# Expert up products of two pairs in one block of 64-feature products, and the first two transposes side by side: an eight-core vision tower kernel

## The chip, the cores and the metric

The kernel runs on the eight cores of one Trainium2 chip. Each core has four of the 32 images (64 tokens) and all the weights, and no core speaks to another. The metric is device time in microseconds (us) of the slowest core.

## What is computed

A patch embedding (768 to 192 features), four Mamba layers each with a layer norm and a residual, a layer norm, then a mixture of eight experts, and a last layer norm. The change lies in the experts alone. The reference, cut to them:

```
router_logits = jnp.einsum('th,eh->te', xf, Wr)
topk_vals, topk_idx = jax.lax.top_k(router_logits, TOP_K)
routing_weights = jax.nn.softmax(topk_vals, axis=-1)
h = jnp.einsum('th,efh->etf', xf, Wi) + bi[:, None, :]
h = jax.nn.gelu(h, approximate=False)
expert_out = jnp.einsum('etf,ehf->eth', h, Wo) + bo[:, None, :]
...
out = jnp.einsum('tk,tkh->th', routing_weights, gathered)
```

There are 8 experts, 192 features in, 768 hidden features, 2 experts for each token. All is float32.

## The kernel before

It is written engine by engine, each engine's instructions in an order written out by hand, with semaphores between the engines. All eight experts are computed for all 64 tokens, and a gate that is zero for the experts not chosen weighs the hidden features. The experts go in four pairs, p = 0 to 3; the two experts of a pair (o = 0, 1) fill the upper and the lower 64 partitions of a tile. Each pair's 768 hidden features go in two halves of 384.

Steps of a pair, with their lines:

- `up_rest` (TensorE, L604): the last 64 of the 192 input features. Four products of 64 rows by 64 columns of the array, one for each expert and half, each with 384 columns streamed. They begin the sums in the PSUM banks `up_bank[p % 2]`: pairs 0 and 2 use `psC`, pairs 1 and 3 use `psB`.
- `up_main` (TensorE, L609): the first 128 features, 128 rows by 64 columns, two products for each half; they end the sums and count up `up_mm`.
- `bias` (VectorE, L1000): adds the bias and takes the sum out of PSUM; counts up `biased`.
- `gelu` (ScalarE, L789); counts up `gelu_done`.
- `gated_hidden` (VectorE, L1042): times the gate, into `hgw`; counts up `gated`.
- `transposes` (TensorE, L620): three 128x128 transposes for each half, the first half into `psX2`, the second into `psZ`. They wait for `gated` of that half.
- `hidden_copy` (ScalarE L797 for the first half, VectorE L1049 for the second): takes the transposes out of PSUM.
- `down_proj` (TensorE, L629): twelve products for each half, 128 rows by 64 columns, 192 columns streamed, all summed in `psY`.

A float32 product is two records of TensorE in the trace, one for each pass; a transpose is one. Products of different experts or halves lie in different parts of the array and run side by side.

TensorE runs its list strictly in order. In VectorE's list the bias of pair 0's first half stands ahead of the steps that build the gate (L1025 to L1031), and for pair p from 1 on the order is bias, bias, copy of pair p - 1, gated, gated. Before it, TensorE has the router's products (L593, L594); behind pair 0 and 1's products it has one transpose of the gate (L650). Weights come over the SP queue and are waited for with `ld_exp[p]`. TensorE's order:

```
up_proj(0)
up_proj(1)
... gate transpose (L650)
halves(transposes, 0)
up_proj(2)
halves(transposes, 1)
halves(down_proj, 0)
up_proj(3)
halves(transposes, 2)
```

Of the kernel before, what the change touches and what calls it, by code (L numbers as in the profile page):

```python
# [93 lines left out]
def tower_program(nc, patches, tok_w, tok_b, in_w, xp_w, dt_w, out_w, lngb, gtok, smalls, a_log,  # L94
# [8 lines left out]
    with ctx:  # L103
# [6 lines left out]
        def sem(name):  # L110
            return ctx.enter_context(nc.semaphore(name))
# [149 lines left out]
        ld_exp = [sem(f"ld_exp{p}") for p in range(PAIRS)]  # L261
# [32 lines left out]
        up_mm, biased, gelu_done, gated, tr_mm = sem("up_mm"), sem("biased"), sem("gelu_done"), sem("gated"), sem("tr_mm")  # L294
# [3 lines left out]
        LDLAY, LDFFN, LDEXP = 16 * 3, 16 * 7, 16 * 10  # L298
# [6 lines left out]
        with nc.Block() as block:  # L305
# [49 lines left out]
            def _(pe):  # L355
# [237 lines left out]
                pe.matmul(psO[:, 256:256 + E], hT[:, 0, :], wra_sb[:, :], start=True, stop=False)  # L593
                pe.matmul(psO[:, 256:256 + E], hT[0:DB, 1, :], wrb_sb[:, :], start=False, stop=True).then_inc(logit_mm, 1)  # L594

                def up_rest(p):

                    pe.wait_ge(ld_exp[p], LDEXP)
                    if p >= 2:
                        pe.wait_ge(biased, 2 * (p - 2) + 2)  # L600
                    for o in range(2):
                        for half in range(2):
                            rows = slice(half * DB, (half + 1) * DB)
                            pe.matmul(up_bank[p % 2][half][o * NTOK:(o + 1) * NTOK, 0:HALF], hT[rows, 1, 0:NTOK],  # L604
                                      wib_sb[rows, 2 * p + o, :], start=True, stop=False, skip_group_check=True)
# [30 lines left out]
                    pe.wait_ge(gateT_done, 1)  # L636
                    pe.matmul(psO[0:NTOK, 0:D], gateT[:, :], bo_sb[:, :], start=True, stop=False)

                def up_proj(p):
                    up_rest(p)  # L640
                    halves(up_main, p)

                def halves(step, p):
                    step(p, 0)
                    step(p, 1)

                up_proj(0)
                up_proj(1)
                pe.wait_ge(gate_done, 1)
                pe.transpose(psO[0:E, 320:320 + NTOK], gate[0:NTOK, :], ident[0:NTOK, 0:NTOK]).then_inc(gateT_mm, 1)  # L650
                halves(transposes, 0)
                up_proj(2)
                halves(transposes, 1)
                halves(down_proj, 0)
                up_proj(3)
                halves(transposes, 2)
                halves(down_proj, 1)
                halves(transposes, 3)
# [548 lines left out]
```

## Time and profile before

| what | value |
|---|---|
| median of three runs | 131.34 us (131.09 to 131.76) |
| the profiled execution, its own time | 130.95 us |
| its span, slowest core (core 1) | 129.2 us |
| spans of the eight cores | 128.0 to 129.2 us |
| TensorE (PE) busy | 117.8 us, 91% of the span |
| VectorE (DVE) busy | 82.3 us, 64% |
| ScalarE (ACT) busy | 65.7 us, 51% |
| GpSimd (POOL) busy | 50.3 us, 39% |

The profile is of one execution, of its slowest core. PE is TensorE's products, PEld its weight loads, which lie beside products. 1.75 us of the execution's own time lie outside the span. Times of a row are us from the span's start. The names that the trace gives to tiles: `dtA` is `hgw`, `dA` is `hg`, `hs` is `hgT`, `psX` is `psX2`.

### The profile page before, as it was taken

To read this page: it belongs to the slowest core of one execution; us is meant where nothing else is said; L and a number is where in the kernel's file an instruction comes from. 1 tells how busy PE (TensorE), PEld (TensorE's weight loads), DVE (VectorE), ACT (ScalarE), POOL (GpSimd) and SP (SyncE) were. 2 spreads that over 40 slices of the span, in tenths; PEclk is the share of its full clock that TensorE was granted. 3 is DMA by queue.
4 is the path that set the end of the run, shared out by engine and by line. 5 is a ranking of instruction groups with operands and counts; after the bars stand their busy time and mean duration, and the time that the engine had idled before them with its cause. 6 is when DMAs were issued, how large, how long until landed. Compare 5 with 4: busy or idle time off the path is not lost.

```text
span 129.2 us, 2645 instructions; the slowest of 8 cores (128.0 to 129.2 us)
## 1 busy us (share of the span) xinstructions
PE 117.8 (91%) x926; PEld 85.0 (66%) x926; DVE 82.3 (64%) x222; ACT 65.7 (51%) x188; POOL 50.3 (39%) x79
## 2 busy tenths in 40 slices
PE   6999998998999899899989989988999999999970
PEld 2369776875877687587768748766975434647840
DVE  6626479964737996473799747379975578825121
ACT  3004889703686980368698036859801265508101
POOL 4001589920158992014799302479930000000000
PEclk9999999999999999999999999999999999999999
DMA  2994998000059299999999999980000000000000
GB/s 77 218 205 91 274 275 193 11 3 0 0 138 223 47 238 212 251 288 295 289 266 289 272 256 243 262 218 10 3 0 5 0 0 0 0 5 0 0 0 15
DMA packets 8068, 16.70 MB, mean 129 GB/s; under 512 B 1948, under 2 KB 4440, under 8 KB 8056
## 3 DMA queue, kind: packets, MB, share of 16 engines
q1 hardware_dynamic: 7256, 16.22, 49.7%
q10 hardware_dynamic: 800, 0.32, 1.4%
q8 instruction: 7, 0.11, 0.4%
q14 instruction: 5, 0.04, 0.1%
HBM read 16.49 MB, written 0.05 MB: 128 GB/s over the span
## 4 chain that ended last, share of the span: by engine, by line
PE 78%; DVE 8%; ACT 8%; issue 5%
PE psY L489 18%; PE psY L537 7%; PE psY L629 6%; ACT dA L706 5%; PE psZ L373 4%; PE psO L499 4%; PE psC L373 3%; DVE hs L879 3%; PE psX L409 3%; PE psX L454 2%; PE psC L609 2%; PE psB L609 2%; PE psZ L454 2%; PE psO L363 2%; PE psX L425 2%
## 5 line engine op out<-in xcount | busy, mean ns | idle before, releaser
L489 PE MATMUL psY<-hs,ident 128*128 128x192 f32 x128 | 24.1, 339 | 0.1
L489 PEld LDWEIGHTS psY<-hs,ident 128*128 128x128 f32 x128 | 20.4, 189 | 3.1 <-DVE hs L900 1.2
L706 ACT ACTIVATE dA<-dt,na_sb 128x60 f32<-128x60 f32 x72 | 18.2, 335 | 4.3 <-DVE dt L857 4.3
L1110 POOL TENSOR_TENSOR hs<-hs,Cb 128x384 f32<-128x384 f32 x20 | 19.5, 995 | 0.0
L1101 POOL TENSOR_TENSOR dtA<-dt,na_sb 128x384 f32<-128x384 f32 x20 | 16.6, 851 | 1.7 <-POOL BCs L1084 1.7
L537 PE MATMUL psY<-zeros 128*128 128x512 bf16 x41 | 12.9, 454 | 1.0 <-DVE zeros L936 1.0
L712 ACT ACTIVATE dA<-dtA 128x360 f32<-128x360 f32 x20 | 9.1, 497 | 2.3 <-POOL dtA L1101 2.3
L735 ACT ACTIVATE lnv<-mv,veps_col 64x1 f32<-64x1 f32 x4 | 1.2, 295 | 17.2 <-DVE mv L913 17.2
L1119 POOL TENSOR_TENSOR xTb<-xT,lngb_sb 96x128 f32<-96x128 f32 x4 | 1.6, 395 | 18.3 <-DVE xT L934 18.3
L629 PE MATMUL psY<-wo_sb,hs 128*64 128x192 f32 x96 | 8.5, 329 | 0.0
L537 PEld LDWEIGHTS psY<-zeros 128*128 128x128 bf16 x41 | 4.3, 113 | 5.9 <-issue 3.0
L879 DVE TENSOR_TENSOR_SCAN hs<-dA,psX 128x384 f32<-128x384 f32 x8 | 7.6, 950 | 0.5
L629 PEld LDWEIGHTS psY<-wo_sb,hs 128*64 128x64 f32 x96 | 6.6, 137 | 1.3 <-issue 0.5
L454 PE MATMUL psB<-Bd,uT 64*128 64x128 f32 x48 | 7.5, 289 | 0.0
L879 DVE TENSOR_TENSOR_SCAN hs<-dA,psZ 128x384 f32<-128x384 f32 x8 | 7.4, 928 | 0.0
L789 ACT ACTIVATE dA<-hb 128x384 f32<-128x384 f32 x8 | 4.1, 521 | 6.4 <-DVE hb L1000 6.2
L743 ACT ACTIVATE lnv<-mv,eps_col 64x1 f32<-64x1 f32 x2 | 0.6, 294 | 10.8 <-DVE mv L913 10.8
L1127 POOL TENSOR_TENSOR xd<-xc,sm_sb 128x192 f32<-128x192 f32 x4 | 2.0, 511 | 10.3 <-ACT xc L679 10.3
L373 PE MATMUL psZ<-xT,inw_sb 96*128 96x128 f32 x48 | 6.0, 275 | 0.0
L499 PE MATMUL psO<-outw_sb,yg 128*64 128x192 f32 x24 | 4.7, 333 | 1.4 <-DVE yg L908 1.4
L454 PEld LDWEIGHTS psB<-Bd,uT 64*128 64x128 f32 x48 | 5.9, 187 | 0.0
L454 PE MATMUL psX<-Bd,uT 64*128 64x128 f32 x24 | 3.6, 284 | 2.4 <-DVE hs L879 2.4
(181 smaller groups left out, 252.6 us busy)
## 6 DMA issues: line engine op xcount, KB each, us to landing
wo_sb<-in_wo_dram SPq DMA_DIRECT2D x8, 576.0 KB, 15.5
wia_sb<-in_wi_dram SPq DMA_DIRECT2D x8, 288.0 KB, 13.7
inw_sb<-in_in_w_dram SPq DMA_DIRECT2D x3, 576.0 KB, 7.1
bi_sb<-in_bi_dram SPq DMA_DIRECT2D x2, 768.0 KB
wib_sb<-in_wi_dram SPq DMA_DIRECT2D x16, 96.0 KB, 14.1
outw_sb<-in_out_w_dram SPq DMA_DIRECT2D x4, 288.0 KB, 4.2
xpw_sb<-in_xp_w_dram SPq DMA_DIRECT2D x4, 192.0 KB
wia_sb<-in_wi_dram SPq DMA_DIRECT2D x8, 96.0 KB, 13.7
```

What stands on the lines that cost most here:

```text
L373: return pe.matmul(dst, inw_sb[:, l % 2, k, e * 128:(e + 1) * 128], xT[:, l, k, :], start=(k == 0), stop=(k == 1))
L454: mm = pe.matmul(by_state(dBu(i), i)[:, c, :, :], uT[rows, c, :], Bd[rows, 2 * j:2 * j + 2, :], start=True, stop=True, skip_group_check=True)
L489: mm = pe.matmul(y_in, ident[:, :], by_state(unit(hs, i), i)[:, :, n, :], start=False, stop=last, skip_group_check=True)
L499: mm = pe.matmul(psO[0:NTOK, 0:D], yg[:, c, :], outw_sb[:, l, c, :], start=(c == 0), stop=(c == C - 1))
L537: pe.matmul(bank[:, :], zeros[:, :], zeros[:, 0:1].to_broadcast([128, 512]), start=True, stop=True)
L609: mm = pe.matmul(up_bank[p % 2][half][o * NTOK:(o + 1) * NTOK, 0:HALF], hT[:, 0, 0:NTOK], wia_sb[:, 2 * p + o, half * HALF:(half + 1) * HA ...
L629: mm = pe.matmul(down[o * NTOK:(o + 1) * NTOK, :], hgT[:, p % 2, f, o * NTOK:(o + 1) * NTOK], wo_sb[:, 2 * p + o, f, :], start=(p == 0 and ...
L706: a = act.activation(seqs(by_state(unit(dA, i), i)[:, c, n, :])[:, :, 1:T], seqs(dt[:, c, :])[:, :, 1:T], ACT.Exp, scale=na_sb[:, l, c, U0 ...
L712: act.activation(seqs(unit(dA, i))[:, :, 1:T], seqs(unit(dtA, i))[:, :, 1:T], ACT.Exp).then_inc(dA_done, 1)
L879: dve.tensor_tensor_scan(unit(hs, i), unit(dA, i), dBu(i), 0.0, ALU.mult, ALU.add).then_inc(scan_done, 1)
L1101: pool.tensor_tensor(by_state(unit(dtA, i), i), dt[:, :, :].unsqueeze(2).to_broadcast([128, C, n, NTOK]), na_sb[:, l, :, n0:n0 + n].unsque ...
L1110: pool.tensor_tensor(by_state(unit(hs, i), i), by_state(unit(hs, i), i), Cb[:, U0[i]:U0[i] + n, :].unsqueeze(1).to_broadcast([128, C, n, N ...
```

## The change

`up_rest` loses its waits to a new `up_rests(p)`, which waits for the weights and the banks of pairs p and p + 1 and then issues the 64-row products of both. TensorE's order then has `up_rests(0)` ahead of both main products of pairs 0 and 1, both pairs' transposes 0 and 1 ahead of `up_rests(2)`, and pair 0's down products between the main products of pairs 2 and 3. The lists of the other engines stay as they are.

```
+def up_rests(p):
+    for q in (p, p + 1):
+        pe.wait_ge(ld_exp[q], LDEXP)
+        if q >= 2:
+            pe.wait_ge(biased, 2 * (q - 2) + 2)
+    up_rest(p)
+    up_rest(p + 1)
 def up_rest(p):
-    pe.wait_ge(ld_exp[p], LDEXP)
-    if p >= 2:
-        pe.wait_ge(biased, 2 * (p - 2) + 2)
...
-def up_proj(p):
-    up_rest(p)
-    halves(up_main, p)
...
-up_proj(0)
-up_proj(1)
+up_rests(0)
+halves(up_main, 0)
+halves(up_main, 1)
 pe.wait_ge(gate_done, 1)
 pe.transpose(psO[0:E, 320:320 + NTOK], gate[0:NTOK, :], ident[0:NTOK, 0:NTOK]).then_inc(gateT_mm, 1)
 halves(transposes, 0)
-up_proj(2)
 halves(transposes, 1)
+up_rests(2)
+halves(up_main, 2)
 halves(down_proj, 0)
-up_proj(3)
+halves(up_main, 3)
 halves(transposes, 2)
```

## Rows read from the trace of the kernel before

**Rows 1.** Page, part 4: shares of the chain that ended last, by engine.

```profile
PE 78%; DVE 8%; ACT 8%; issue 5%
```

**Rows 2.** Timeline of TensorE, experts: start, us, engine, line, tile, shape, count.

```profile
103.50 0.88 PE L604 MATMUL psC<-wib_sb,hT 64*64 64x384 f32 x8
104.30 1.51 PE L609 MATMUL psC<-wia_sb,hT 128*64 128x384 f32 x8
105.74 0.88 PE L604 MATMUL psB<-wib_sb,hT 64*64 64x384 f32 x8
...
107.99 0.22 PE L650 MATMUL psO<-ident,gate 64*8 64x64 f32 x1
108.14 0.55 PE L620 MATMUL psX<-ident,dtA 128*128 128x128 f32 x3
108.52 0.49 PE L620 MATMUL psZ<-ident,dtA 128*128 128x128 f32 x3
108.94 0.88 PE L604 MATMUL psC<-wib_sb,hT 64*64 64x384 f32 x8
...
111.19 0.55 PE L620 MATMUL psX<-ident,dtA 128*128 128x128 f32 x3
...
111.99 2.17 PE L629 MATMUL psY<-wo_sb,hs 128*64 128x192 f32 x24
114.09 0.88 PE L604 MATMUL psB<-wib_sb,hT 64*64 64x384 f32 x8
...
116.34 0.55 PE L620 MATMUL psX<-ident,dtA 128*128 128x128 f32 x3
```

**Rows 3.** Timeline of TensorE in narrow stretches: single passes of these blocks.

```profile
103.87 0.50 PE L604 MATMUL psC<-wib_sb,hT 64*64 64x384 f32 x4
...
104.68 0.49 PE L609 MATMUL psC<-wia_sb,hT 128*64 128x384 f32 x2
...
105.00 0.49 PE L609 MATMUL psC<-wia_sb,hT 128*64 128x384 f32 x2
...
105.32 0.49 PE L609 MATMUL psC<-wia_sb,hT 128*64 128x384 f32 x2
...
113.83 0.33 PE L629 MATMUL psY<-wo_sb,hs 128*64 128x192 f32 x2
```

**Rows 4.** Timeline of VectorE, experts; in brackets idle before and what ended it.

```profile
105.22 0.56 DVE L1000 TENSOR_TENSOR hb<-psC,bi_sb 128x384 f32<-128x384 f32 x1 [0.43 <-PE psC L609]
...
107.27 0.41 DVE L1042 TENSOR_SCALAR dtA<-dA,gateP 128x384 f32<-128x384 f32 x1
107.94 0.42 DVE L1042 TENSOR_SCALAR dtA<-dA,gateP 128x384 f32<-128x384 f32 x1 [0.26 <-ACT dA L789]
108.28 1.02 DVE L1000 TENSOR_TENSOR hb<-psB,bi_sb 128x384 f32<-128x384 f32 x2
109.21 0.55 DVE L1049 COPY hs<-psZ 128x384 f32<-128x384 f32 x1
109.67 0.82 DVE L1042 TENSOR_SCALAR dtA<-dA,gateP 128x384 f32<-128x384 f32 x2
...
112.58 0.74 DVE L1042 TENSOR_SCALAR dtA<-dA,gateP 128x384 f32<-128x384 f32 x2
...
117.73 0.74 DVE L1042 TENSOR_SCALAR dtA<-dA,gateP 128x384 f32<-128x384 f32 x2
```

**Rows 5.** Page, part 2, 40 slices of 3.23 us: TensorE's granted clock in tenths; GB/s.

```profile
PEclk9999999999999999999999999999999999999999
...
GB/s 77 218 205 91 274 275 193 11 3 0 0 138 223 47 238 212 251 288 295 289 266 289 272 256 243 262 218 10 3 0 5 0 0 0 0 5 0 0 0 15
```

**Rows 6.** Groups of L537, first 6 us, then 98.7 to 101.5 us: busy, mean ns.

```profile
L537 PE MATMUL psY<-zeros 128*128 128x512 bf16 x12 | 5.3, 632 | 1.0 <-DVE zeros L936 1.0
...
L537 PE MATMUL psY<-zeros 128*128 128x512 bf16 x13 | 3.0, 379 | 0.0
```

**Rows 7.** Timeline of TensorE, third layer: its longest idle behind the first microsecond.

```profile
66.60 0.34 PE L454 MATMUL psX<-Bd,uT 64*128 64x128 f32 x1 [0.63 <-DVE hs L879]
```

## The prediction

> **What bounds the kernel now.** I read the chain of waits first: TensorE holds 78% of the chain that ended last [rows 1], so one looks for what TensorE waits for. The change touches only the experts, so the next view is TensorE's timeline there [rows 2]: from 103.50 to 116.34 us block follows block, and no row carries an idle time. This stretch is bound by TensorE's own work. Then I asked how that work is spent within a block, by single passes [rows 3], and what VectorE hands to TensorE, by VectorE's timeline [rows 4]. There the reader sees that from 107.94 to the end of the row at 109.67 VectorE also works without a pause: each step begins where the one before lets it, and none waits for TensorE. So two engines are nearly full side by side, and TensorE is full only because pair 2's up products (108.94 to 111.19 us) lie between pair 0's transposes and pair 1's.
>
> **What the change saves: switches of the array's form.** Within `up_main` a pass of 384 columns begins .32 us behind the one before (105.00 to 105.32) [rows 3]. Where the form changes it costs more. From 64-row to 128-row products: the last pass begins at 103.87, the next block at 104.30 [rows 2, 3], .43 instead of .32, and the first pass of the new block lasts .38 (104.30 to 104.68) instead of .32, together .11 + .05 = .16. Back, 105.32 to 105.74 is .42: .10 + .05 = .15. From down products to 64-row products, with steps of .163 (eleven steps from 111.99 to 113.83 are 1.84, the first .05 longer), 113.83 to 114.09 is .26: .10 + .05 = .15. The two switches with transposes I take at .15 as well, the middle of these.
>
> In the first block the order rest, main, rest, main becomes rest, rest, main, main: two switches fewer, .31. In the second, transposes 0, rest 2, main 2, transposes 1, down 0, rest 3, main 3, transposes 2 become transposes 0 and 1, rest 2 and 3, main 2, down 0, main 3, transposes 2: four fewer, .61. Sum: .92 us saved, all of it on TensorE's path. No product, no DMA and no step of another engine is added or taken away; SP's and POOL's lists are untouched.
>
> Two things in this the trace doesn't show. A third and fourth pass of 64-row products in one block: between .32 (the steady step of the same 384 columns) and .37 (the first step of that block, 103.50 to 103.87); I take .32, since the first step's extra stands at every change of form and nowhere else in these rows, and keep .20 for four passes as the bad end. And down products right behind `up_main` and back: between no switch and .15 each. Both stream through 128 rows and 64 columns, and down products of one half follow those of the other at the same .163; I take nothing, and keep .30. The Trainium skill, TensorEngine Tiling (Array Packing), section Key Properties, says that changing the tiling mode drains TensorE and that changing the tile alone does not. By it these two joints are free, and the sum is the one I make; by the upper bound it would be .30 worse.
>
> **What the change costs: a later chain on VectorE.** The block of eight 64-row products lasts .37 + .32 + .32 + .43 = 1.44 us, so pair 0's main products begin at 104.94 instead of 104.30, .64 later. VectorE sits waiting for just these: its bias at 105.22 had .43 idle before it, ended by `psC` of L609 [rows 4], and it is .05 behind the end of that pass (104.68 + .49 = 105.17) [rows 3]. Queued behind that bias on VectorE are the gate, the second bias, both gated steps of pair 0, and then pair 1's. All move by .64, for the only other wait in the rows, .26 for ScalarE at 107.94, is for a GELU that itself follows the second bias.
>
> **The new order, step by step**, with a signal at .05:
> - Main products of pairs 0 and 1: .38 + six steps of .32 + .42 = 2.72, so the gate's transpose comes at 104.94 + 2.72 = 107.66 (before 107.99), and TensorE is ready for pair 0's transposes .15 later [rows 2], at 107.81.
> - Their first half needs the gated step that ended at 107.27 + .41 = 107.68, now 108.32; start 108.37. Idle .56. Three transposes take .38 (108.14 to 108.52): 108.75.
> - The second half needs 107.94 + .42 = 108.36, now 109.00; start 109.05. Idle .30. Free at 109.43.
> - Pair 1's first half now stands right behind, where 2.25 us of pair 2's products stood. It needs the first of the two steps at 109.67, which ends .41 in, at 110.08, now 110.72; start 110.77. **Idle 1.34.** Free at 111.15.
> - The second half needs 110.49, now 111.13; start 111.18, idle .03.
> - The 64-row products follow .42 later (108.52 to 108.94 [rows 2]), at 111.60. Their new wait, for pair 1's two biases, is for steps that end by 109.30 + .64, and the weights came in long before: the load falls to 10 GB/s in the 28th slice, at 87 us [rows 5]. Neither wait costs anything.
> - From there: rests 1.44, main 2 .38 + 3 x .32 = 1.34, down 0 twelve steps of .163 = 1.95, main 3 3 x .32 + .42 = 1.38. Pair 2's transposes begin at 117.71; before, at 116.34 [rows 2].
>
> That is 1.37 us later. The ledger agrees: idle .56 + .30 + 1.34 + .03 = 2.23, two restarts out of idle at .05 each, less .92, make 1.41. I take **1.4**.
>
> Behind this point nothing is regained: the list is the same, and the transposes of pair 2 find their gated steps done, for these ended 2.1 us behind main 2 (112.58 + .74 against 111.19) [rows 2, 4] and would now end near 116.5. Pair 3's ended at 117.73 + .74 = 118.47 and move with main 3, as do the transposes that need them.
>
> The profiled execution took 130.95 us and would take 132.35. The median of the runs is .39 above it, and against that the forecast is 131.34 + 1.4 = **132.7 us**.
>
> **Rivals.**
> - *The lower clock.* TensorE would stand idle for 2.2 of the 3.8 us from 107.81 to 111.60. In the trace of before its longest idle, .63 us [rows 7], left the granted clock at full [rows 5], so a longer one is untried. At the start 12 streams of 512 columns took 5.3 us, .44 each, later ones .23 [rows 6]: that is 1.2 against 2.4 GHz. If the clock fell in the stall and the low level lasted as long as those 5.3 us, about the 2.8 us of work in rests and main 2 would take twice as long, + 2.8: 135.5 us. The Trainium skill, TensorE: Matmul & The Clock Gate, section Why this matters for your kernels, warns of idle gaps in mid-kernel between bursts for this reason. Against it: no single idle exceeds 1.4 us, transposes lie between, and work is dense on both sides. I give it .05.
> - *The switches win (the other side).* If a change of form really costs much more than the starts of passes show, six fewer outweigh the stall. The place is the second block; the point is (2.23 + .10) / 6 = .39 us a switch. At .45 it would be 2.33 - 2.70, - .4 us: 130.9 us. For it stands that every switch in the rows costs something; against it that three kinds read alike, .15 to .16, less than half of what is needed. I give .03.
> - *VectorE gives way.* If pair 0's later start is mostly absorbed, pair 1's gated steps end at 110.49 as before; transposes of its second half then start at 110.54, rests at 110.96, and the end is .75 later: 132.1 us. For it, .43 and .26 us of idle in VectorE's rows; against it, both idles hang on what is moved. If a part of the switches came off as well, it would land within .5% of before, about 131.9: I give .07 to that.
>
> **How the numbers follow.** What a measurement of this kernel can tell from no change is about .5%, .66 us. The forecast's own mechanism, with the end between + .75 (no shift of VectorE) and 1.4 + .20 + .30 = + 1.9 (both bounds), has .85 and is slower by over .5% throughout; with the clock's .05, slower has .90, the same .07, faster .03. The range is 132.1 to 133.2 widened by what the runs of before spread about their median (-.25, + .42): **131.9 to 133.6**. It leaves out the clock's case and the faster one.
>
> **What would show it.** In the changed kernel's timeline: eight 64-row products as one block of some 1.45 us, the bias of pair 0's first half near 105.86, three idle times of TensorE ahead of transposes (.56, .30, 1.34), ended by the gated step of VectorE, no gap between main 2, down 0 and main 3, and pair 2's transposes near 117.7. I am wrong if pair 1's transposes start before 110.4 us, if the clock reads below full behind them, or if the blocks of equal form run with gaps.

## The result, and the profile after

The changed kernel takes 133.77 us (median of four runs, 133.47 to 134.18) beside 131.22 us of the kernel before; the ratio is 1.0202, with a 95% interval of 1.0175 to 1.0229. A second measurement on another occasion gave 1.0157 (1.0116 to 1.0197). It is slower, as forecast, but by 2.55 us and not by 1.4: outside the range. Some executions, of the kernel before as well, are some per cent longer because the cores of one die (one half of the chip) run at a lower clock; these are left out of every median, ratio and count below. The lines of `up_rest`, `up_main`, `transposes` and `down_proj` are now L610, L615, L626 and L635, those of the bias and the gated step L1004 and L1046.

The first view is that of the eight cores: span and mean granted clock. Some lines of it:

```profile
core 0: 131.9 us, clock 0.984
core 1: 130.4 us, clock 1.000
...
core 3: 131.1 us, clock 0.987
core 4: 130.8 us, clock 0.986
...
core 7: 130.4 us, clock 1.000
```

They are not alike. Three cores (0, 3 and 4) have a mean clock of .984 to .987 and the other five one of .994 or more, and the slowest core, which sets the time, is one of the three. So the trace has two kinds of core, and each is read by itself. First core 1, where the clock held; the timeline of TensorE (start, us, engine, line, tile, shape, count; in brackets idle before and what ended it):

```profile
103.34 0.88 PE L610 MATMUL psC<-wib_sb,hT 64*64 64x384 f32 x8
104.03 0.82 PE L610 MATMUL psB<-wib_sb,hT 64*64 64x384 f32 x8
104.79 1.51 PE L615 MATMUL psC<-wia_sb,hT 128*64 128x384 f32 x8
106.13 1.46 PE L615 MATMUL psB<-wia_sb,hT 128*64 128x384 f32 x8
107.52 0.22 PE L653 MATMUL psO<-ident,gate 64*8 64x64 f32 x1
108.22 0.55 PE L626 MATMUL psX<-ident,dtA 128*128 128x128 f32 x3 [0.48 <-DVE dtA L1046]
108.91 0.55 PE L626 MATMUL psZ<-ident,dtA 128*128 128x128 f32 x3
110.63 0.55 PE L626 MATMUL psX<-ident,dtA 128*128 128x128 f32 x3 [1.17 <-DVE dtA L1046]
111.01 0.50 PE L626 MATMUL psZ<-ident,dtA 128*128 128x128 f32 x3
111.44 0.88 PE L610 MATMUL psC<-wib_sb,hT 64*64 64x384 f32 x8
112.13 0.82 PE L610 MATMUL psB<-wib_sb,hT 64*64 64x384 f32 x8
112.89 1.51 PE L615 MATMUL psC<-wia_sb,hT 128*64 128x384 f32 x8
114.23 2.12 PE L635 MATMUL psY<-wo_sb,hs 128*64 128x192 f32 x24
116.18 1.46 PE L615 MATMUL psB<-wia_sb,hT 128*64 128x384 f32 x8
117.57 0.55 PE L626 MATMUL psX<-ident,dtA 128*128 128x128 f32 x3
...
125.86 0.54 PE L668 MATMUL psO<-dsum,ident 128*64 128x192 f32 x2
```

This is the forecast, nearly to the hundredth. The stretch begins .16 earlier than in [rows 2]. The eight 64-row products last 104.79 - 103.34 = 1.45 us (forecast 1.44). Pair 2's transposes begin 117.57 - 103.34 = 14.23 behind the first product, where before it was 116.34 - 103.50 = 12.84: 1.39 later (forecast 1.37). Main 2, down 0 and main 3 follow each other in 1.34, 1.95 and 1.39 us, without a switch. Both idle times in brackets end with VectorE's gated step. They are shorter than the .56 and 1.34 of the forecast, which count from when the next product could have started, while the trace lets a product end later than that. Counted from start to start, as the forecast did, the three are .55 (108.22 - 107.52 less .15), .31 (108.91 - 108.22 less .38; no row shows it as idle) and 1.34 (110.63 - 108.91 less .38).

VectorE on the same core shows why: its wait for the first main products is 1.07 in place of the .43 in [rows 4], and the gated steps behind it move with it.

```profile
105.70 0.56 DVE L1004 TENSOR_TENSOR hb<-psC,bi_sb 128x384 f32<-128x384 f32 x1 [1.07 <-PE psC L615]
...
107.76 0.41 DVE L1046 TENSOR_SCALAR dtA<-dA,gateP 128x384 f32<-128x384 f32 x1
108.43 0.42 DVE L1046 TENSOR_SCALAR dtA<-dA,gateP 128x384 f32<-128x384 f32 x1 [0.26 <-ACT dA L793]
...
110.16 0.73 DVE L1046 TENSOR_SCALAR dtA<-dA,gateP 128x384 f32<-128x384 f32 x2
```

Then core 0, the slowest. TensorE's timeline is the same to within .03 us up to the long idle time, and then it is not:

```profile
110.60 0.90 PE L626 MATMUL psX<-ident,dtA 128*128 128x128 f32 x3 [1.17 <-DVE dtA L1046]
111.30 0.85 PE L626 MATMUL psZ<-ident,dtA 128*128 128x128 f32 x3
112.07 1.56 PE L610 MATMUL psC<-wib_sb,hT 64*64 64x384 f32 x8
113.41 1.08 PE L610 MATMUL psB<-wib_sb,hT 64*64 64x384 f32 x8
114.43 1.51 PE L615 MATMUL psC<-wia_sb,hT 128*64 128x384 f32 x8
...
119.11 0.55 PE L626 MATMUL psX<-ident,dtA 128*128 128x128 f32 x3
...
127.40 0.54 PE L668 MATMUL psO<-dsum,ident 128*64 128x192 f32 x2
```

The same three transposes take .70 us (110.60 to 111.30) where core 1 takes .38, and the 64-row products 2.36 (112.07 to 114.43) where it takes 1.45. From 114.43 on the blocks last as on core 1. The reason stands in the view of stretches (us, busy time and instructions of PE, PEld, DVE, ACT and POOL, granted clock, DMA share, GB/s):

```profile
core 0: us, PE busy (x) PEld busy (x) DVE busy (x) ACT busy (x) POOL busy (x), PEclk, DMA share, GB/s
107.00:110.50 3.50, 1.81 (x11) 0.70 (x7) 3.17 (x10) 2.10 (x5) 0.00 (x0) 1.00 0.00 0
110.60:113.90 3.30, 3.30 (x18) 1.94 (x22) 0.28 (x1) 0.00 (x0) 0.00 (x0) 0.50 0.00 0
114.00:117.40 3.40, 3.40 (x38) 2.07 (x31) 1.97 (x5) 1.35 (x3) 0.00 (x0) 1.00 0.02 5
```

The granted clock of that stretch is .50, that is 1.2 GHz in place of 2.4; before it, from 107.0 to 110.5, it is full and TensorE is busy for 1.81 of 3.5 us, by the trace's own ends of products. Core 1's three stretches all read 1.00. The price: pair 2's transposes begin 15.79 behind the first product on core 0 and 14.23 on core 1, **1.56 us** for one fall. Cores 3 and 4 take 15.82, the other five 14.22 to 14.23. And the page of the slowest core has the fall in its row of the clock, where [rows 5] showed none (the 8 at the end lies behind the experts, where TensorE has no more work):

```profile
PEclk9999999999999999999999999999999997799998
```

So 1.39 us are the stall less the switches, on every core, and 1.56 to 1.59 us are the fall on those cores where it came. The slowest core's span grew by 131.9 - 129.2 = 2.7 us, the profiled execution by 133.70 - 130.95 = 2.75; that is less than 1.39 + 1.56, because core 0 began the experts .18 us earlier than the core of [rows 2]. How much of a fall the time shows depends on the core that it meets: core 4 fell too, but had begun the experts at 102.18 us, 1.14 ahead of core 0, and its span is 130.8 us.

### The profile page after: what moved, and what is told of

Read it like the earlier page. It is cut to its first block, busy times and chain, and to the rows that moved or that the text cites. A ratio compares the mean times of both kernels' runs of the same rounds, so it can differ in the third digit from the quotient of the medians.

```text
span 131.9 us, 2641 instructions; the slowest of 8 cores (130.4 to 131.9 us)
## 1 busy us (share of the span) xinstructions
PE 117.9 (89%) x921; PEld 85.8 (65%) x926; DVE 82.1 (62%) x222; ACT 65.8 (50%) x188; POOL 50.3 (38%) x79
## 4 chain that ended last, share of the span: by engine, by line
PE 70%; DVE 10%; ACT 8%; issue 5%; DMA 5%; SPq 0%
PE psY L489 18%; PE psY L635 6%; ACT dA L710 5%; DMA tokw_sb<-in_tok_w_dram 5%; PE psZ L373 4%; PE psO L499 4%; PE psC L373 3%; PE psY L537 3%; DVE hs L883 3%; PE psX L409 3%; PE psX L454 2%; PE psZ L454 2%; PE psX L425 2%; PE psC L610 2%; PE psC L615 2%
## 5 line engine op out<-in xcount | busy, mean ns | idle before, releaser
L537 PE MATMUL psY<-zeros 128*128 128x512 bf16 x36 | 11.1, 440 | 1.3 <-DVE zeros L940 1.0
L635 PE MATMUL psY<-wo_sb,hs 128*64 128x192 f32 x96 | 8.4, 328 | 0.0
L537 PEld LDWEIGHTS psY<-zeros 128*128 128x128 bf16 x41 | 4.1, 110 | 5.7 <-issue 2.7
L635 PEld LDWEIGHTS psY<-wo_sb,hs 128*64 128x64 f32 x96 | 6.7, 137 | 1.5 <-issue 0.7
L1004 DVE TENSOR_TENSOR hb<-psC,bi_sb 128x384 f32<-128x384 f32 x4 | 2.2, 557 | 5.7 <-PE psC L615 5.5
```

The source lines that it names most:

```text
L537: pe.matmul(bank[:, :], zeros[:, :], zeros[:, 0:1].to_broadcast([128, 512]), start=True, stop=True)
L635: mm = pe.matmul(down[o * NTOK:(o + 1) * NTOK, :], hgT[:, p % 2, f, o * NTOK:(o + 1) * NTOK], wo_sb[:, 2 * p + o, f, :], start=(p == 0 and ...
```

## The experiments

From here on one number stands for the experts: from the start of the first 64-row product to the start of the last product of the kernel (`dsum` with the identity), on the slowest core of the profile. Before, it is 124.63 - 103.50 = 21.13 us:

```profile
124.63 0.54 PE L664 MATMUL psO<-dsum,ident 128*64 128x192 f32 x2
```

In the changed kernel it is 22.52 on core 1 and 24.08 on core 0. Where the clock holds, this stretch does not depend on when the experts begin, which differs between cores and executions (102.18 to 103.70 us on the eight cores of the changed kernel's profile). A fall of the clock is seen in a core's mean: .983 to .987 where it came, .990 and above where it did not. The ratio is that to the kernel before, measured again beside each group of runs (medians of 131.06 to 131.47 us), so ratios compare better than times. The edits are cut to the lines that move, with the waits in words; they are against the changed kernel unless another is named.

| kernel | experts, us | against before | ratio of times (interval) |
|---|---|---|---|
| changed, clock held / fell | 22.52 / 24.08 | + 1.39 / + 2.95 | 1.0202 (1.0175 to 1.0229) |
| all three idle times filled | 22.52 | + 1.39 | 1.0116 (1.0073 to 1.0159) |
| long idle time filled | 22.52 | + 1.39 | 1.0122 (1.0078 to 1.0166) |
| short idle times filled | 22.52 | + 1.39 | 1.0115 (1.0072 to 1.0158) |
| first half alone | 21.74 | + .61 | 1.0037 (1.0009 to 1.0065) |
| second half alone | 21.95 | + .82 | 1.0061 (1.0036 to 1.0086) |
| changed, gate first | 21.64 | + .51 | 1.0043 (1.0011 to 1.0075) |
| first half, gate first | 20.83 | - .30 | .9980 (.9954 to 1.0006) |
| pair 3 pulled, wait ahead of both | 21.32 | + .19 | 1.0006 (.9981 to 1.0032) |
| pair 3 pulled, wait between | 20.83 | - .30 | .9978 (.9954 to 1.0003) |
| both merges without idle time | 20.51 | - .62 | .9946 (.9926 to .9965) |
| the same, more blocks joined | 20.21 | - .92 | .9944 (.9923 to .9964) |

**Is it the idle time that lets the clock fall?** Streams of zeros into `psY`, as the kernel has them elsewhere, fill it.

```
-halves(transposes, 0)
+keep_busy(2)
+transposes(0, 0)
+keep_busy(1)
+transposes(0, 1)
+keep_busy(5)
 halves(transposes, 1)
```

> The changed kernel with TensorE's three idle times filled by streams of zeros into psY (two, one and five streams of 512 columns, some .47, .21 and 1.07 us into idle times of .56, .30 and 1.34 us). Theory (the stall costs 1.4 us net, and the rest of the 2.55 us is TensorE's clock, which falls in the idle stretch on some of the eight cores, of which the slowest counts): the granted clock stays full on all cores, and the time is that of the changed kernel's cores without a fall, about 131.2 + 1.4 = 132.6 us. Rival (the fall has another cause, or the missing 1.2 us lie elsewhere): still about 133.8 us.

Measured: 132.75 us, the experts 22.52 us, and no core under .990. The work became more and the time less: the intervals of the two ratios, 1.0073 to 1.0159 and 1.0175 to 1.0229, do not touch. The fall does hang on the idle time; the rival is out, and the time is within .2 us of the one expected without a fall.

**Which of the idle times?** First the long one alone is filled (`keep_busy(5)` ahead of pair 1's transposes), then, in another kernel, the short ones alone (`keep_busy(2)` and `keep_busy(1)` as above).

> The changed kernel with the long idle time alone filled (five streams of zeros ahead of pair 1's transposes), the two short ones left. Theory (the fall comes from the idle stretch as a whole, not from any one idle time of the lengths seen): clock full on all cores, 132.6 us as with all three filled. Rival (the short ones are enough): falls to 0.984 on some cores, 133.5 us.

> The changed kernel with the two short idle times filled (two streams and one stream of zeros) and the long one ahead of pair 1's transposes left. Theory (the fall comes from the idle stretch as a whole; with the second half alone the long idle time by itself brought no fall): clock full on all cores, 132.6 us. Rival (in the changed kernel the long idle time is enough): some cores fall to 0.984 to 0.987, 133.5 us.

Measured with the long one filled: 132.68 us and no fall in six executions, though the first short idle time is there in full:

```profile
108.88 0.55 PE L626 MATMUL psX<-ident,dtA 128*128 128x128 f32 x3 [0.48 <-DVE dtA L1047]
...
110.16 1.03 PE L537 MATMUL psY<-zeros 128*128 128x512 bf16 x4
```

With the short ones filled: a ratio of 1.0115 and no fall in four executions, though the long idle time is there in full:

```profile
111.20 0.55 PE L626 MATMUL psX<-ident,dtA 128*128 128x128 f32 x3 [1.18 <-DVE dtA L1049]
```

Neither the short ones nor the long one by themselves brought a fall; in the runs it took both. Filling either part kept the clock.

**The changed kernel once more**, beside the last of these on the same chip.

> The changed kernel once more, beside the kernel above on the same chip. Theory: cores in which the clock falls in each execution, these about 1.2 to 1.5 us longer than the others, and 133.7 us. Rival (the falls belonged to the chip of the first measurement): clock full, 132.6 us.

Measured: 133.46 us. Both measurements together have nine executions. In eight of them two to five cores fell, in one none, and that one took 132.70 us, the time forecast. Of the 72 cores of these executions 24 fell, one in three. In the profile of this run two cores fell; their experts take 24.15 us, those of the other six 22.52 to 22.53, so the fall costs 1.63 us here.

**The first half alone**: the block of `up_rests(0)`, and then the order of before.

```
 up_rests(0)
 halves(up_main, 0)
 halves(up_main, 1)
 ... gate transpose
 halves(transposes, 0)
+wait, up_rest(2), halves(up_main, 2)
 halves(transposes, 1)
-up_rests(2)
-halves(up_main, 2)
 halves(down_proj, 0)
+wait, up_rest(3)
 halves(up_main, 3)
```

> The first half of the change alone: the 64-row products of pairs 0 and 1 in one block, all behind it in the order of before. Theory (VectorE's chain moves by .64 us, which TensorE then waits for ahead of pair 0's transposes): idle .56 and .30 us, pair 2's products at 109.47 in place of 108.94 on the scale of the profile of before, + .5 us, 131.7 us, clock full on most cores. Rival (the later start is absorbed by VectorE's idle times): - .3 us from two switches of form saved, 130.9 us.

Measured: + .61 us in the experts, 131.59 us, no fall. Two switches saved, and still slower: the later start of VectorE's chain is real.

**The second half alone**: pairs 0 and 1 as before, then the transposes of both, `up_rests(2)` and the rest of the changed order.

> The second half alone: pairs 0 and 1 as before, then the transposes of both, the 64-row products of pairs 2 and 3 in one block, and so on. Theory: no shift of VectorE, one idle time of 1.3 us ahead of pair 1's transposes, four switches saved: + .7 us, 132.0 us where the clock holds. The idle stretch is 2.1 us in place of 3.8; if the clock falls here as often as in the changed kernel, + 1.9 us, 133.1 us. Rival (the two halves cost the same by themselves, as far as the clock is concerned): 1.2 us of fall in both.

Measured: + .82 us, 131.96 us, and no fall in twelve executions, with the long idle time alone:

```profile
110.10 0.55 PE L626 MATMUL psX<-ident,dtA 128*128 128x128 f32 x3 [1.13 <-DVE dtA L1055]
```

The halves by themselves add up to + 1.43, about the 1.39 of the changed kernel without a fall. The fall alone belongs to neither half: it appears only where both are.

**Undoing the delay of VectorE.** The bias of pair 0's first half goes behind the steps that build the gate; TensorE's order is that of the changed kernel.

```
-bias(0, 0)
 dve.wait_ge(w2_done, 1)
 ...
 ... gw1, gw2, gate, gateP
+bias(0, 0)
 bias(0, 1)
```

> The changed kernel with VectorE's bias of pair 0's first half moved behind the steps that build the gate, so that those no longer queue behind it. Theory (the cost of the first half is the .64 us by which VectorE's chain waits for the later main products): the two shorter idle times of TensorE go, pair 2's 64-row products start .94 us earlier than in the changed kernel, the idle stretch ends up as short as in the kernel with the second half alone, where no clock fell; so + .4 us over before, 131.5 us, clock full. Rival (the fall hangs on the one long idle time ahead of pair 1's transposes, which stays at 1.3 us): some cores still fall, and the time is 132.5 us or more.

Measured: + .51 us in the experts, ratio 1.0043, no fall. Of the 1.39 us .88 go by moving one line on an engine that the change doesn't touch, and the fall with them. What is left is the long idle time, 1.15 us by its row, less what the switches save. Here no work was added, and the clock held with the short idle times gone.

**The first half with the gate first.** The same move, on the first half alone.

> The first half of the change alone (64-row products of pairs 0 and 1 in one block) with the gate's steps ahead of VectorE's first bias. Theory (the merge itself saves two switches at .15 us, and all of its cost in the run of the first half alone was the bias standing ahead of the gate): no idle time ahead of pair 0's transposes, - .3 us, 130.8 us. Rival (VectorE is late all the same): + .2 to + .5 us, 131.3 to 131.6 us.

Measured: - .30 us in the experts, 130.76 us; the interval of the ratio just takes in 1, so the gain is seen in the profile and not in the times. In the profile the merge itself is a gain, of two switches at .15, as the ledger had it; what it lost in the run of the first half alone was the order on VectorE. The move by itself, without the merge, was not run; in [rows 2] TensorE has no idle time that it could take away.

**Merging the second pair without moving transposes.** Pair 3's 64-row products are put behind pair 2's, pair 1's transposes stay behind pair 2's main products, and pair 3's main products follow pair 0's down products. Pairs 0 and 1 are as in the kernel before.

```
 halves(transposes, 0)
-halves(transposes, 1)
 up_rests(2)
 halves(up_main, 2)
+halves(transposes, 1)
 halves(down_proj, 0)
 halves(up_main, 3)
```

> The order of before with one thing changed: the 64-row products of pair 3 stand right behind those of pair 2, ahead of pair 2's main products, and pair 3's main products right behind pair 0's down products. Nothing waits longer, two switches of form are saved. Theory (a switch costs .15 us, joints of equal form nothing): - .3 us, 130.9 us. Rival (a switch saved is lost elsewhere, or the joint of down and main products costs as much): no difference, 131.2 us.

This expectation missed: + .19 us, no gain. The timeline shows the wait that I had overlooked: `up_rests` waits for pair 1's biases (L1013 here), which free pair 3's bank, ahead of pair 2's products too.

```profile
109.39 0.88 PE L610 MATMUL psC<-wib_sb,hT 64*64 64x384 f32 x8 [0.43 <-DVE hb L1013]
```

So the wait went between the two (the edit is against the run above):

```
-up_rests(2)
+wait for pair 2, up_rest(2)
+wait for pair 3, up_rest(3)
```

> As the kernel with pair 3's 64-row products pulled ahead, but with the wait for pair 1's biases between the products of pair 2 and pair 3 in place of ahead of both. Theory (the .3 us of two switches were saved there and lost again to .43 us of idle time at that wait): no idle time, - .3 us, 130.8 us. Rival (a switch is worth less): no difference.

```profile
109.13 0.88 PE L610 MATMUL psC<-wib_sb,hT 64*64 64x384 f32 x8
109.83 0.82 PE L610 MATMUL psB<-wib_sb,hT 64*64 64x384 f32 x8
```

Measured: no idle time, - .30 us in the experts, 130.72 us; here too the interval of the ratio just takes in 1. Pair 2's products (.70 us) cover the wait for pair 3's bank.

**Both merges that cost no idle time, together.**

> The two merges that cost no idle time, together: 64-row products of pairs 0 and 1 in one block with the gate's steps ahead of VectorE's first bias, and pair 3's 64-row products behind pair 2's with the wait between them; pair 1's transposes stay behind pair 2's main products. Theory (four switches saved, nothing waits): - .3 - .3 = - .6 us, 130.6 us. Rival (the two gains share a wait, VectorE's chain being late for one of them): - .3 us, 130.9 us.

```profile
103.58 0.88 PE L610 MATMUL psC<-wib_sb,hT 64*64 64x384 f32 x8
...
108.71 0.88 PE L610 MATMUL psC<-wib_sb,hT 64*64 64x384 f32 x8
...
115.80 0.55 PE L626 MATMUL psX<-ident,dtA 128*128 128x128 f32 x3
...
124.09 0.54 PE L681 MATMUL psO<-dsum,ident 128*64 128x192 f32 x2
```

Measured: 130.30 us, ratio .9946 (.9926 to .9965), the experts - .62 us: four switches at .15. Pair 2's transposes begin 12.22 behind the first product (before: 12.84), and no row in this stretch has an idle time. This version beats the kernel before by about half a per cent, and so the changed kernel too.

**More blocks joined.** From the version above: main 2 and main 3 in one block, pair 3's transposes behind pair 2's and into the bank `psC`, with VectorE's and ScalarE's lists reordered to fit.

```
 halves(up_main, 2)
+halves(up_main, 3)
 halves(transposes, 1)
 halves(down_proj, 0)
-halves(up_main, 3)
 halves(transposes, 2)
+halves(transposes, 3)
 halves(down_proj, 1)
-halves(transposes, 3)
```

> As the kernel with both merges, and main products of pairs 2 and 3 in one block, and pair 3's transposes right behind pair 2's (pair 3's into psC, VectorE's and ScalarE's lists reordered to fit: bias of pair 3 ahead of pair 1's copy, gated step of pair 3 ahead of pair 2's copy). Theory (two switches more are saved): - .9 us, 130.3 us. Rival (pair 3's gated steps are late for their transposes, or the copies for the down products): an idle time there, 130.6 us or more.

Measured: the experts - .92 us as expected, but the ratio, .9944, is that of the version above: .3 us more are in the profile's stretch and not to be told from it in the times.

## Why the prediction was right in its direction and wrong in its size

- **The saving.** Taken at .92 us for six switches. The runs show .30 for two (twice), .62 for four and .92 for six. Right. The joints of down and main products, left open between nothing and .15, are free: 1.95 us for twelve steps on core 1. The Trainium skill, TensorEngine Tiling (Array Packing), section Key Properties, has a change of the tiling mode drain TensorE, and not a change of the tile alone; the trace agrees, with .15 us for a change of form and nothing at these joints.
- **VectorE's chain.** Taken at .64 us late; its wait grew from .43 to 1.07. Right, and with the gate first that part of the cost is gone.
- **The stall.** 1.37 by steps, 1.39 measured on the cores where the clock held. Right, and nothing was regained behind it: the whole stretch of the experts is 1.39 us longer there. The case in which VectorE absorbs the shift is out: its wait grew by the whole .64.
- **The clock.** This is the step that failed. I put it at .05 and so left it out of the sum, with the reason that no single idle time exceeds 1.4 us, that transposes lie between and that work is dense on both sides. The three facts are true and the conclusion is not: the clock fell on one core in three, and the runs with parts filled show that the idle times count together. Nor does the chance reckon with eight cores, of which the slowest sets the time. With one core in three falling, all eight are spared with a chance of (2/3)^8 = .04, if cores fall independently (an estimate from 24 of 72); one of nine executions was spared. A risk of this size on one core is nearly a certainty in such a metric. The sign that the prediction named, a clock below full behind pair 1's transposes, is there.
- **The clock's price.** Taken at 2.8 us, from the length of the low level at the start of the kernel [rows 6]; it was 1.56 to 1.63 on the five cores profiled. (That the start ran at the low level was read from the .44 us of its streams alone; the granted clock reads full there too [rows 5].) On core 0 the low level lasted from about 110.6 to 113.9 us, shorter than the 5.3 assumed, and nearly all of it fell on work, which then took about twice as long. The forecast with a fall at the measured price would have been 131.34 + 1.39 + 1.56 = 134.3. The slowest of the four executions took 134.18; the median, 133.77, is less. In the profiled execution the fallen cores began the experts .18 to 1.32 us ahead of the core of [rows 2], and the time does not show the whole price; the other executions have no trace that would tell.
- **The warning of the Trainium skill**, TensorE: Matmul & The Clock Gate, section Why this matters for your kernels, against idle gaps between bursts in mid-kernel, bears on this step: the trace agrees that the clock falls behind idle time. It differs in the kind of gap: here several, each shorter than those that the section warns of and with transposes between, came ahead of a granted clock of .50 (idle rows of .48 and 1.17 us).
- **What stays open.** What decides which cores fall in one execution and which don't was not tried. In the two profiles of the changed kernel the five that fell began the experts at 102.18 to 103.32 us and the eleven others at 103.09 to 103.80; whether that is more than chance is not shown. Nor is it shown whether the transposes between the idle times count as work for the clock or as idle time: no run put other work in their place alone.

## What to carry to other kernels

Joining blocks of one array form saves a small, steady price per switch (.15 us here), so it pays only while nothing waits longer for it: look at what the other engines need first out of the block, and at work that was only there to cover a wait. If a reordering leaves TensorE idle in pieces, add the pieces of the stretch together, and read the granted clock of every core, since the slowest sets the time, before taking a stall's cost to be its own length. Split a joint wait so that each block waits for its own bank alone.

## What the runs showed of the hardware that was not expected

In the changed kernel the clock fell to half behind a stretch in which no idle row exceeds 1.17 us, while the kernel with the second half alone kept it full with an idle row of 1.13 us; and more work, streams of zeros whose results nobody uses, made the kernel faster (ratios 1.0115 to 1.0122 against 1.0202). Beside the second measurement of the changed kernel, 1.0157, only the one with the short parts filled was run, at 1.0115; there the intervals overlap, and it is the clock that tells them apart, with 11 of 40 cores fallen and none of 32. Where the clock holds, the experts' stretch is the same 22.52 us, to within .01, on the eleven cores of the two profiles of the changed kernel and on the slowest core of the three kernels with parts filled. So a gain of .3 us that the times cannot tell is plain in the profile.
